# The last batch of an attention block: softmax sums by group and half, LN2, FFN and store by halves of the tokens

**Profile.** How to read it: one execution, slowest core, us unless ns; L and a number is a source line. 1 busy time by engine, 2 the same in 40 slices (tenths; PEclk the granted TensorE clock), 3 DMA queues, 4 the chain that set the end, 5 groups by cost and what they waited for, 6 DMA issues and landing times.

```text
span 1464.3 us, 24903 instructions
## 1 busy us (share of the span) xinstructions
PE 1320.0 (90%) x8744; PEld 646.2 (44%) x8744; DVE 1099.4 (75%) x3284; ACT 769.8 (53%) x1106; POOL 333.1 (23%) x291
## 2 busy tenths in 40 slices
PE   3579989899998999989998999999999999999955
PEld 2224434444553445544454445544454445544424
DVE  5588768868778787878888688787888788788403
ACT  1216656455545565545564555565655555564620
POOL 5300330116101350014401152013500252010102
PEclk9759989999999999999999999999999999999977
DMA  2771186506862086613766068631856068531140
GB/s 88 128 148 44 57 151 134 116 10 117 165 139 75 29 162 135 132 41 74 145 148 114 17 114 153 139 90 45 160 123 139 30 111 148 118 91 17 54 107 29
DMA packets 99468, 147.73 MB, mean 101 GB/s; under 512 B 17608, under 2 KB 53896, under 8 KB 99344
## 3 DMA queue, kind: packets, MB, share of 16 engines
q1 hardware_dynamic: 99344, 146.15, 47.6%
HBM read 102.31 MB, written 34.62 MB: 94 GB/s over the span
## 4 chain that ended last, share of the span: by engine, by line
PE 60%; DVE 27%; issue 5%; DMA 3%; POOL 1%; ACT 1%; SPq 1%; DVEq 0%; ACTq 0%; POOLq 0%
PE sm L1062 13%; PE u L1095 13%; PE st L1079 11%; DVE sm L788 9%; DVE xn L773 4%; DVE mx L792 4%; PE sm L1040 4%; PE sm L1025 4%; PE sm L1045 3%; PE sm L1004 3%; PE st L1077 3%; DVE stats L750 2%; DVE mx L788 2%; PE sm L997 2%; PE sm L1001 2%
## 5 line engine op out<-in xcount | busy, mean ns | idle before, releaser
L686 ACT ACTIVATE prob<-st 128x1024 f32<-128x1024 f32 (+3 forms) x768 | 586.7, 812 | 388.7 <-PE st L1079 384.6
L788 DVE CUSTOM_DVE_ANT_0 sm<-sm,mask_qk 128x128 f32<-128x128 f32 (+3 forms) x1024 | 480.7, 515 | 132.8 <-PE sm L1062 129.4
L1062 PE MATMUL sm<-ks,qs 96*128 96x512 bf16 (+3 forms) x1536 | 456.2, 340 | 55.9 <-DVE mx L788 35.9
L1079 PE MATMUL st<-qs,ks 99*128 99x512 bf16 (+3 forms) x1536 | 416.1, 333 | 0.6 <-ACT prob L686 0.5
L792 DVE TENSOR_REDUCE mx<-sm 128x1 f32<-128x512 f32 x512 | 334.9, 687 | 48.6 <-PE sm L1062 45.2
L1095 PE MATMUL u<-prob,vs 128*32 128x512 f32 (+3 forms) x3072 | 329.2, 503 | 1.3 <-ACT us L674 1.0
L1062 PEld LDWEIGHTS sm<-ks,qs 96*128 96x128 bf16 x1536 | 138.8, 98 | 330.8 <-DVE mx L788 109.4
L1077 PE MATMUL st<-mask_kq,ident_b 128*128 128x128 bf16 x1024 | 208.4, 223 | 9.5 <-DMA qs<-mrow 9.4
L1079 PEld LDWEIGHTS st<-qs,ks 99*128 99x128 bf16 x1536 | 151.4, 100 | 120.0 <-issue 23.0
L578 POOL TENSOR_TENSOR rstd<-var,half 128x8 f32<-128x8 f32 x16 | 26.3, 1644 | 624.0 <-DVE var L767 624.0
L788 DVE DVE_READ_ACCUMULATOR2_ANT mx<- 128x1 f32 x1024 | 144.7, 141 | 0.0
(11 more groups left out here) (123 smaller groups left out, 1030.0 us busy)
## 6 DMA issues: line engine op xcount, KB each, us to landing
parts_scratch<-parts SPq DMA_DIRECT2D x32, 768.0 KB, 6.7
qs<-parts_scratch SPq DMA_DIRECT2D x192, 128.0 KB, 4.8
ks<-parts_scratch SPq DMA_DIRECT2D x192, 128.0 KB, 7.5
w<-L_ffn_W_dram SPq DMA_DIRECT2D x16, 1024.0 KB, 5.4
xa<-L_attn_x_dram SPq DMA_DIRECT2D x8, 1024.0 KB, 5.7
uc<-us SPq DMA_DIRECT2D x128, 64.0 KB, 2.4
w<-L_attn_x_dram SPq DMA_DIRECT2D x8, 1024.0 KB, 6.3
w<-inv_scratch SPq DMA_DIRECT2D x16, 512.0 KB
```

The costliest lines, as they stand in the source:

```text
L686: nc.scalar.activation(prob[:, n % 2, 2 * pair:2 * pair + 2, q0:NQ], st[:, pair, :, q0:NQ], ACT.Exp, scale=SCALE).then_inc(s["exped"], 1)
L788: last = nc.vector.tensor_tensor_reduce(out=scores, in0=scores, in1=mask_qk[:, NQ - w:NQ], scale=1.0, scalar=LOWEST, op0=ALU.add, op1=ALU. ...
L1062: last = mm(bank[:, j * w:(j + 1) * w], qs[0:ROWS, h, qb * P:(qb + 1) * P], ks[0:ROWS, h, k0:k0 + w], start=True, stop=True)
L1079: last = mm(st[:, pair, j, q0:NQ], ks[:, h, kb * P:(kb + 1) * P], qs[:, h, qh * NQ + q0:(qh + 1) * NQ], start=not diagonal, stop=True, ski ...
```

**Old kernel.**

| quantity | value |
|---|---|
| median of 3 runs | 1465.74 us (1458.52 to 1468.09) |
| profiled execution, its own time | 1466.27 us |
| profiled span | 1464.3 us |
| TensorE busy | 1320.0 us (90%) |
| VectorE busy | 1099.4 us (75%) |
| ScalarE busy | 769.8 us (53%) |
| GpSimd busy | 333.1 us (23%) |
| chain that ended last | PE 60%, DVE 27%, issue 5%, DMA 3% |
| stretch from 1380 us to 1403 us | VectorE busy 3.75 of 23.00 us, GpSimd 0.00 |
| stretch from 1403 us to 1425 us | TensorE busy 7.70 of 22.00 us |
| stretch from 1425 us to 1441 us | TensorE busy 8.71 of 16.00 us |
| stretch from 1441 us to 1464 us | TensorE busy 13.01 of 23.00 us |

**Task.**

```python
# x: 8 batches x 1024 tokens x 256, f32; 16 heads of 16; one weight set W1, b1, W2, b2 per batch
mod = (_silu(L0_c) @ L0_wmod).reshape(8, 6, 1, -1)
sa, ca, ga, sb, cb, gb = (mod[:, i] for i in range(6))      # ga, gb: magnitude raised to at least 0.25
h = _layernorm(x) * (1 + ca) + sa
c_q, c_kv = h @ W_dq, h @ W_dkv
Q, K, V = c_q @ W_uq, c_kv @ W_uk, c_kv @ W_uv              # each reshaped to (B, S, 16, 16)
scores = where(causal, einsum('bqhd,bkhd->bhqk', Q, K) / 4, -inf)
x = x + ga * (einsum('bhqk,bkhd->bqhd', softmax(scores), V).reshape(B, S, 256) @ W_o)
h = _layernorm(x) * (1 + cb) + sb
x = x + gb * ((h @ W1.T + b1) @ W2.T + b2)                  # no activation between the two
```

**Patch.** Only the last batch is handled otherwise. Its sums are stored, inverted and read back in four pieces: groups 0 and 1 (inverted at slot 30), group 2 (slot 42), the first query half of group 3 (slot 43), and the second half of group 3, after the last slot. The inverses land in `cqT` and in `hT[:, 1, :]`, and GpSimd multiplies the first three pieces; the fourth is multiplied by VectorE. The residual x is taken from `xa`, where LN1 had it, and is not loaded again. In the epilogue, statistics, LN2, FFN, bias and store are done once for each half of the tokens. The four output products keep their place ahead of all LN2 transposes in TensorE's order; the last two wait for the fourth piece. The reciprocal of the fourth piece stands behind the bias task in VectorE's order.

```diff
-    EPILOGUE = tasks_of("post")
+    HALVES = range(QH)
+    EPILOGUE = W12 + [BIAS] + ATTN_OUT + [task for i in HALVES for task in LN2_T[i * KD:(i + 1) * KD] + FFN[i * QB // 2:(i + 1) * QB // 2]]
...
-    PRODUCER.update({task: LN2_T[-1] for task in FFN})
+    PRODUCER.update({task: LN2_T[task[-1] // (QB // 2) * KD + KD - 1] for task in FFN})
...
+        x1_last = xa
+        inv_last = (cqT, hT[:, 1, :])
...
+        piece_rows = ((0, 2 * GH * T), (2 * GH * T, 3 * GH * T), (3 * GH * T, 3 * GH * T + GH * QB), (3 * GH * T, 3 * GH * T + GH * QB))
+        def piece_of(rows_d, p):
+            if p < 2:
+                return rows_d[(0, 2 * GH)[p]:(2 * GH, 3 * GH)[p], :]
+            return rows_d[3 * GH:4 * GH, :].rearrange("h n -> (h n)").rearrange("(i h n) -> i h n", i=QH, h=GH)[p - 2]
...
+            def store_half(i):
+                b, g = B - 1, G - 1
+                sp.wait_ge(s["u_taken"], b * G * QH + g * QH + i + 2)
+                cols = slice(i * NQ, (i + 1) * NQ)
+                for j in range(GH):
+                    sp.dma_start(piece_of(sums_d, 2 + i)[j:j + 1, :], us[j * VC + DK:j * VC + DK + 1, g % 2, cols])\
+                      .then_inc(half_sums_stored[i], 16)
+                for j in range(GH):
+                    h = g * GH + j
+                    sp.dma_start(uc[h % HT * DK:(h % HT + 1) * DK, h // HT, cols],
+                                 us[j * VC:j * VC + DK, g % 2, cols]).then_inc(half_u_stored[i], 16)
+            def load_piece(p):
+                b = B - 1
+                if p == 0:
+                    for parity in range(2):
+                        sp.wait_ge(sums_stored[parity], b * H * 8 + GH * 16 + 16)
+                elif p == 1:
+                    sp.wait_ge(sums_stored[0], b * H * 8 + 2 * GH * 16 + 16)
+                else:
+                    sp.wait_ge(half_sums_stored[p - 2], GH * 16)
+                if p == 3:
+                    sp.wait_ge(inv_made[2], 1)
+                a, z = piece_rows[p]
+                sp.dma_start(sums[a:z, :], piece_of(sums_d, p).rearrange("h (c n) -> (h c) n", n=P)).then_inc(sums_in[p], 16)
+            def invert_piece(p):
+                a, z = piece_rows[p]
+                sp.wait_ge(inv_made[p], 1)
+                sp.dma_start(piece_of(inv_d, p).rearrange("h (c n) -> (h c) n", n=P), inv[a:z, :]).then_inc(inv_out[p], 16)
+                sp.wait_ge(inv_out[p], 16)
+                width = S if p < 2 else NQ
+                q0 = NQ if p == 3 else 0
+                h0, nh = ((0, 2 * GH), (0, GH), (GH, GH), (GH, GH))[p]
+                rows = piece_of(inv_d, p).rearrange("h (o n) -> h o n", o=1).broadcast_to([nh, DK, width])
+                sp.dma_start(inv_last[min(p, 1)][h0 * DK:(h0 + nh) * DK, q0:q0 + width], rows).then_inc(inv_in[p], 16)
+            def store_last(i):
+                sp.wait_ge(*taken(epilogue, FFN[(i + 1) * QB // 2 - 1]))
+                sp.dma_start(out_v[:, (B - 1) * T + i * QB:(B - 1) * T + (i + 1) * QB], x1_last[:, i * QB:(i + 1) * QB, :])\
+                  .then_inc(s["out_stored"], 16)
...
                 store_group(b, 1)
+                if not pre:
+                    load_piece(0)
...
                 max_rows(b, 3)
                 load_b1(b, phase, post)
+                if not pre:
+                    invert_piece(0)
                 store_group(b, 2)
+                if not pre:
+                    load_piece(1)
                 if pre:
...
                 load_post(b)
+                if not pre:
+                    store_half(0)
+                    load_piece(2)
+                    invert_piece(1)
+                    invert_piece(2)
...
-            store_group(B - 1, G - 1)
-            load_sums(B - 1)
-
-            sp.wait_ge(s["scratch_ready"], epilogue.base)
-            inverses(B - 1)
-            load_residual(B - 1, epilogue)
-            store_out(B - 1, epilogue)
-            sp.wait_ge(s["out_stored"], B * 16 + 16)
+            store_half(1)
+            load_piece(3)
+            invert_piece(3)
+            for i in HALVES:
+                store_last(i)
+            sp.wait_ge(s["out_stored"], B * 16 + 32)
...
+            def normalise_piece(p):
+                b = B - 1
+                pool.wait_ge(inv_in[p], 16)
+                if p == 0:
+                    for parity in range(2):
+                        pool.wait_ge(us_stored[parity], b * H * 8 + GH * 16 + 16)
+                elif p == 1:
+                    pool.wait_ge(us_stored[0], b * H * 8 + 2 * GH * 16 + 16)
+                else:
+                    pool.wait_ge(half_u_stored[0], GH * 16)
+                if p > 0:
+                    pool.wait_ge(normed, p)
+                k = min(p, 1)
+                rows = slice(*((0, P), (0, P // 2), (P // 2, P))[p])
+                cols = slice(0, S if p < 2 else NQ)
+                nc.gpsimd.tensor_tensor(uc[rows, k, cols], uc[rows, k, cols], inv_last[k][rows, cols], ALU.mult)\
+                  .then_inc(normed, 1)
+            def rstd_half(i):
+                tiles = slice(i * QB, (i + 1) * QB)
+                pool.wait_ge(half_var[i], 1)
+                if i == 0:
+                    pool.wait_ge(normed, 3)
+                nc.gpsimd.tensor_tensor(rstd[:, 1, tiles], var[:, 1, tiles], half[:, tiles], ALU.pow).then_inc(half_rstd[i], 1)
+            def add_bias_half(i):
+                pool.wait_ge(s["bias_ready"], B)
+                pool.wait_ge(half_xn[i], QB)
+                for t in range(i * QB, (i + 1) * QB):
+                    nc.gpsimd.tensor_tensor(x1_last[:, t, :], x1_last[:, t, :], bias[:], ALU.add).then_inc(half_biased[i], 1)
...
-            normalise(B - 1)
-            rstd_of(1, B - 1)
-            add_bias(B - 1)
+            for p in range(3):
+                normalise_piece(p)
+            for i in HALVES:
+                rstd_half(i)
+                add_bias_half(i)
...
+            def invert_piece(p):
+                a, z = piece_rows[p]
+                dve.wait_ge(sums_in[p], 16)
+                if p == 3:
+                    dve.wait_ge(inv_out[2], 16)
+                nc.vector.reciprocal(inv[a:z, :], sums[a:z, :]).then_inc(inv_made[p], 1)
+            def normalise_end():
+                dve.wait_ge(inv_in[3], 16)
+                dve.wait_ge(half_u_stored[1], GH * 16)
+                nc.vector.tensor_tensor(uc[P // 2:P, 1, NQ:S], uc[P // 2:P, 1, NQ:S], inv_last[1][P // 2:P, NQ:S], ALU.mult)\
+                  .then_inc(normed_end, 1)
...
+            def normalised_half(i):
+                dve.wait_ge(half_rstd[i], 1)
+                for t in range(i * QB, (i + 1) * QB):
+                    nc.vector.tensor_scalar(xn[:, t, :], x1_last[:, t, :], mean[:, 1, t:t + 1], rstd[:, 1, t:t + 1],
+                                            ALU.subtract, ALU.mult).then_inc(half_xn[i], 1)
+            def last_work():
+                def take(task):
+                    task_out(epilogue, B, task, B - 1)
+                post_work(B - 1, epilogue, 3)
+                post_work(B - 1, epilogue, 8)
+                for task in W12:
+                    take(task)
+                take(BIAS)
+                invert_piece(3)
+                for i in HALVES:
+                    for j in range(i * QB // 2, (i + 1) * QB // 2):
+                        take(ATTN_OUT[j])
+                        dve.wait_ge(*taken(epilogue, ATTN_OUT[j]))
+                        statistics(1, B - 1, x1_last, range(2 * j, 2 * j + 2))
+                    moments_half(i)
+                    if i == 0:
+                        normalise_end()
+                    normalised_half(i)
+                for task in FFN:
+                    take(task)
...
+                    if not pre and slot in (30, 42, 43):
+                        invert_piece((30, 42, 43).index(slot))
...
+                    if phase is epilogue:
+                        pe.wait_ge(half_xn[half_], QB)
...
+                    if phase is epilogue:
+                        if i == 0:
+                            pe.wait_ge(normed, 3)
+                        elif i == QB // 2:
+                            pe.wait_ge(normed_end, 1)
```

More of the change, by code:

```diff
@@ L313, in build @@
                                                 for n in ("stat_step", "ln_var", "ln_rstd", "xn_ready"))
+        PIECES = 4
+        sums_in, inv_made, inv_out, inv_in = ([sem(f"last_{n}{p}") for p in range(PIECES)]
+                                              for n in ("sums_in", "inv_made", "inv_out", "inv_in"))
+        half_u_stored, half_sums_stored, half_var, half_rstd, half_xn, half_biased = (
+            [sem(f"last_{n}{i}") for i in HALVES] for n in ("u_stored", "sums_stored", "var", "rstd", "xn", "biased"))
+        half_step = [sem(f"last_step{i}") for i in HALVES]
+        normed = sem("last_normed")
+        normed_end = sem("last_normed_end")
+        piece_rows = ((0, 2 * GH * T), (2 * GH * T, 3 * GH * T), (3 * GH * T, 3 * GH * T + GH * QB), (3 * GH * T, 3 * GH * T + GH * QB))
```

(43 more changed lines are left out.)

**Outcome.** The edit saved 1.3% of the run time.

The kernel after takes 1442.36 us (median of 4 runs, 1440.27 to 1446.55), the kernel before, run beside it, 1462.13 us (median of 4, 1458.34 to 1468.09). The ratio is 0.9865, with a 95% interval of 0.9836 to 0.9895: faster by 1.35%. The profiled execution took 1443.41 us by its own time, with a span of 1441.6 us, 22.7 us under the span before.

The account below looks back on a forecast made before the run. The epilogue was taken as one 53.6 us chain; first products at 1410.7 us, last piece at 1418.5, then products, transposes, FFN, add and store to near 1441 us, 23 us off the span. Predicted 1443 us, range 1435 to 1451 us.

Parts of the forecast that it names:

- First two output products right behind the bias: Epilogue: with three of four inverse pieces in the slots, these products can start at 1410.7 us instead of 1430.2 us.
- Last piece of the sums multiplied at about 1418.5 us: Epilogue: reciprocal near 1412 us, about 1 us, store 1.5, broadcast 3, multiply 0.7, so done about 1418.5 us.
- the small broadcast: Epilogue, fourth piece: an estimated 3 us to issue and land a broadcast of 128 KB.
- the 1 us reciprocal: Epilogue, fourth piece on VectorE: about 1 us, starting behind the bias work near 1412 us.
- The missed step: TensorE's granted clock over the output products: should stay higher than 0.74 with a pause of about 4 us.
- The last two output products: Epilogue, after the fourth piece: 3.8 us at 1.89 us each, ending at 1422.3 us.
- The 0.74: Kernel before: TensorE's granted clock taken for the output products after its long pause.
- The first half's transposes and copy: Epilogue, behind the output products: 2.7 us, ending at 1425 us.
- two FFN tasks: Epilogue, behind the first half's transposes and copy: 4.2 us, ending at 1429 us.
- the second half's transposes, copy and FFN: Epilogue, behind the first two FFN tasks: 7 us, ending at 1436 us.
- the store: End of the epilogue, behind the last add of 0.7 us: half a store, an estimated 4 us.
- The forecast's way to no gain: Small transfers queue behind w1's load, clock falls, halves' hand-overs eat the rest: near 1467 us; chance within 1% 0.13.

**Why the prediction was right, and the one step of it that missed.**

**The main cause is that most of the wait for the softmax sums left the epilogue.** Before, TensorE stood idle for 19.5 us between the bias product and the first output product, while the inverses were stored (1.54 us), read back as a broadcast (12.46 us) and multiplied (4.65 us). After, the first output product follows the bias product at once, and TensorE is idle for 4.2 us ahead of the third. The epilogue, counted in the traces from the start of the w12 product to the end, fell from 61.1 us to 37.4 us, by 23.7 us. With the sums alone put back into one piece after the last slot, the kernel took 1454.92 us against 1442.36 us, and its epilogue 52.9 us: 15.5 of the 23.7 us hang on the pieces.

**First two output products right behind the bias.** The forecast had them start at 1410.7 us, as soon as the bias product is done, and so it came: w12, the product ahead of the bias, starts at 1404.17 us, 1.0 us later than before, and the output products at 1411.56 us. GpSimd's third multiply, which they need, ran from 1409.97 us for 1.27 us, so this held by some 0.3 us. In the kernel with 16 unused products in the pause, whose program is the same up to there, the same multiply ended at 1412.2 us and TensorE did wait for it, for 0.23 us.

**Last piece of the sums multiplied at about 1418.5 us** (the terms named for it add up to 1418.2). It was done at 1419.2 us, 1418.2 us without that 1.0 us shift. The estimated 3 us for the small broadcast was 3.42 us, the 1 us reciprocal 0.96 us.

**The missed step: with a pause of about 4 us, TensorE's clock "should stay higher, which the sum assumes".** It did not. The pause was 4.2 us, and the granted clock was 0.56 from 1419.3 to 1425.8 us, so nearly all of that stretch ran at 1.2 GHz, the lower of the clock's two levels. The last two output products took 3.75 and 2.75 us instead of the 3.8 us forecast for both: the term was 2.7 us too small. The comparison behind it was misread, too. The 0.74 that the forecast took for the output products before is of 1425 to 1441 us, over 5 us of which lie ahead of the first of them; over the four themselves it was 0.82, in the second of these rows of the kernel before (the first is of its chain of waits):

```profile
1430.18 5.25 PE st L1040 x16
...
1430.20:1438.90 8.70, 8.69 (x32) 7.06 (x32) 4.33 (x9) 0.00 (x0) 0.00 (x0) 0.82 0.00 0
```

So the two products behind the pause of 19.5 us took 5.25 us, and those behind the pause of 4.2 us took 6.50 us: the shorter pause cost more, not less. That the pause was the reason is shown: with 8 otherwise unused products run inside it, the granted clock stayed at 1.00, the two products took 3.72 us and the epilogue 35.0 us. The Trainium skill, "TensorE: Matmul & The Clock Gate", in "What's actually happening", tells of a gate between 1.2 and 2.4 GHz that is set by how busy the array has lately been; the rows agree, with 0.56 behind the pause and 1.00 where the pause was filled.

**Why the total came out all the same.** The terms behind that step were too large by about as much. The first half's transposes and copy took 2.1 us (forecast 2.7), two FFN tasks 3.7 (4.2), the second half's transposes, copy and FFN 5.8 (7), the store 3.4 (4). Before, the LN2 transposes ran at a granted clock of 0.50 (1444.7 to 1449.3 us) and FFN took 9.37 us at 0.76; after, the clock was 1.00 from 1425.8 to 1437.4 us, which the terms had allowed for only in part. So 1443 us against 1442.36 us is closer than the terms were, since errors of some 2.8 us each way cancelled. That part was luck.

**Halves of the tokens.** The forecast let them overlap statistics, LN2 and FFN. With the tokens whole again and all else kept, the kernel took 1448.64 us and its epilogue 44.7 us, so the halves are worth 7.3 us by the trace and 6.3 us by the medians. They account for most of the 9.6 us that were gained behind the output products; the other 2.2 us are FFN at the full clock, which also came with the tokens whole.

**x kept on chip.** Alone, without pieces or halves, it moved the kernel from 1465.2 to 1461.9 us, a ratio of 0.9981 (0.9956 to 1.0007), which is not resolved. The broadcast then took 10.34 us instead of 12.46 us. What it gives once the broadcasts are small was not tried.

**The forecast's way to no gain.** It had the small transfers of the second and third piece queue behind the 1 MB load of w1, and TensorE's clock fall anyway. The clock fell, and the queueing is there as well, though it cost next to nothing. The third piece's sums, four stores of 2 KB each, were issued from 1392.11 to 1393.62 us, behind that load (1390.57 us) and two smaller ones, and could be loaded only at 1397.91 us. Then the 8 KB store of the same piece's inverses was issued at 1400.39 us, and its broadcast, which waits for it, only at 1406.32 us, while the second piece's 256 KB broadcast, issued at 1399.76 us, was released to GpSimd at 1406.16 us. With 16 unused products in the pause, this chain set the start of the output products, as its chain of waits shows (start us, length us, what):

```profile
1393.66 4.57 DMA sums_scratch<-us
...
1400.73 6.08 DMA inv_scratch<-inv
...
1410.91 1.28 POOL uc L678
...
1412.24 3.72 PE st L1227 x16
```

SyncE issues in order, so in the kernel after, behind the broadcast of 1406.32 us, it stored the last half's sums only at 1406.93 us, though ScalarE had them ready at 1404.84 us. The timeline of SyncE's queue:

```profile
1399.76 0.59 SPq L546 DMA_DIRECT2D hT<-inv_scratch  x1
1400.39 0.45 SPq L540 DMA_DIRECT2D inv_scratch<-inv  x1
1406.32 0.57 SPq L546 DMA_DIRECT2D hT<-inv_scratch  x1
1406.93 1.29 SPq L514 DMA_DIRECT2D sums_scratch<-us  x4
```

These 2.1 us cost nothing that the trace shows, as VectorE came from the bias work to the last reciprocal at 1412.75 us without idling. Whether storing the last sums earlier and inverting them ahead of the bias would shorten the pause was not tried.

**What to carry to other kernels.**

In an epilogue where one engine waits for a chain of small transfers, move all of that chain that doesn't depend on the last slot into the slots: here seven eighths of the sums went there, for three reciprocals of about 1 us each, and that was worth 15.5 us of a 61 us epilogue. Leave the last piece that goes there some slack, since here it was ready only 0.3 us before it was needed. Price what follows each remaining pause at the lower clock as well as at the full one, for a pause of 4.2 us cost another 2.8 us behind it. When a forecast meets the total, set each of its terms beside the trace too, since two misses can cancel.

**What the runs showed of the hardware.**

- A pause of TensorE of 4.2 us was enough to lower its granted clock for what came behind it: 3.75 us for 8 product instructions that take 1.73 us at the full clock. Unused products in the pause kept the clock at 1.00, and the 16 instructions behind it took 3.72 us in place of 6.50 us. When they took longer than the pause (6.91 us for 16), nothing was left of the gain: 1442.89 us against 1442.36 us.
- The length of the pause did not order its cost. The same 16 instructions took 6.50 us behind 4.2 us of idling, 6.60 us behind 17.2 us (x kept alone) and 5.25 us behind 19.5 us (before).
- The clock after a long pause was not the same in different kernels with the same tasks. FFN took 9.37 us before (granted clock 0.76) and 7.16 us (1.00) with x kept alone. What decides this stays open.
- A broadcast read isn't priced by its bytes alone. With four heads outermost, 128 KB took 3.42 us, issue included; 1 MB as two transfers with eight heads each took 10.34 us from the issue of the second, with the DMA engines to itself, at about half of them busy. The view of DMA over the small one, from 1415 to 1419 us of the kernel after, as above in 40 slices, shows a share of two to three tenths:

```profile
DMA  0000000000000021222322232222000000000000
```

- An 8 KB store issued 0.6 us behind a 256 KB broadcast was followed only 5.9 us later by the transfer that waits for it; the same kind of store by itself took 1.33 us. Stores of 2 KB behind a 1 MB load and two smaller ones took 4.57 us from the last one's issue (with 16 unused products, which differs only later).
